# Attention and LoRA block on 8 cores: the stores of rotated q and k and the loads that stack them, with other shapes and another order

**Profiler page.** How to read it: one execution, slowest core, us unless ns; L and a number is a source line. 1 busy time by engine, 2 the same in 40 slices (tenths; PEclk the granted TensorE clock), 3 DMA queues, 4 the chain that set the end, 5 groups by cost and what they waited for, 6 DMA issues and landing times.

```text
span 426.0 us, 6292 instructions; the slowest of 8 cores (414.5 to 426.0 us)
## 1 busy us (share of the span) xinstructions
PE 366.4 (86%) x2290; PEld 192.6 (45%) x2290; DVE 293.2 (69%) x541; ACT 210.9 (50%) x338; POOL 137.6 (32%) x142
## 2 busy tenths in 40 slices
PE   0789988535998994899999999999999899879896
PEld 0677866313653341333333443343433233358684
DVE  4675995452888984768888878878978631429852
ACT  1542223210127753465866666956756767411751
POOL 1745969790014022002612113923024240300000
PEclk9898999685999998889999999999999999969969
DMA  8911233243323377122233224133101123700001
GB/s 200 328 63 42 82 103 114 96 88 124 115 69 85 106 242 204 48 59 81 78 101 85 85 95 124 56 86 116 52 5 53 55 97 54 195 3 0 2 1 49
DMA packets 21491, 38.79 MB, mean 91 GB/s; under 512 B 4564, under 2 KB 11220, under 8 KB 21460
## 3 DMA queue, kind: packets, MB, share of 16 engines
q1 hardware_dynamic: 18804, 36.16, 28.8%
q10 hardware_dynamic: 2656, 2.23, 1.6%
HBM read 27.64 MB, written 10.60 MB: 90 GB/s over the span
## 4 chain that ended last, share of the span: by engine, by line
PE 60%; DMA 8%; ACT 5%; DVE 4%; issue 3%; SPq 2%; POOL 1%; ACTq 0%
PE bank L1113 16%; PE bank_pair L1096 13%; PE bank L207 11%; DMA out_by_group<-out_raw 3%; DMA k_parts<-w_in 3%; PE bank L214 2%; DVE row_max L239 2%; ACT probs L1042 2%; DMA k_stack<-k_parts 2%; PE bank_pair L70 2%; PE bank_pair L72 2%; PE bank_pair L71 2%; PE bank L70 1%; ACT out_raw L947 1%; SPq L123 1%
## 5 line engine op out<-in xcount | busy, mean ns | idle before, releaser
L1042 ACT ACTIVATE probs<-bank_pair 128x1024 f32<-128x1024 f32 (+1 forms) x192 | 147.6, 811 | 81.3 <-PE bank_pair L1096 80.6
L239 DVE TENSOR_REDUCE row_max<-bank 128x1 f32<-128x384 f32 (+3 forms) x152 | 91.4, 636 | 25.9 <-PE bank L214 24.7
L1096 PE MATMUL bank_pair<-q_stack,k_stack 98*128 98x512 bf16 (+3 forms) x384 | 93.8, 331 | 8.3 <-DMA q_stack<-neg_rows 4.8
L1004 POOL TENSOR_SCALAR_AFFINE_SELECT probs<-probs 128x512 f32<-128x512 f32 x64 | 42.5, 664 | 172.3 <-ACT probs L1042 172.3
L207 PE MATMUL bank<-k_stack,q_stack 96*128 96x512 bf16 (+3 forms) x330 | 91.4, 334 | 1.1 <-ACT out_raw L947 0.6
L1113 PE MATMUL bank<-probs,v_group 128*32 128x512 f32 (+3 forms) x768 | 83.2, 506 | 5.3 <-ACT out_raw L947 5.3
L239 DVE TENSOR_REDUCE row_max_early_keys<-bank 128x1 f32<-128x512 f32 x112 | 71.2, 684 | 14.2 <-PE bank L207 14.1
L1096 PEld LDWEIGHTS bank_pair<-q_stack,k_stack 98*128 98x128 bf16 x384 | 30.4, 98 | 59.0 <-ACT probs L1042 26.6
L207 PEld LDWEIGHTS bank<-k_stack,q_stack 96*128 96x128 bf16 x330 | 30.4, 98 | 49.1 <-DVE row_max_early_keys L239 13.9
L214 PE MATMUL bank<-causal,ident_b 128*128 128x128 bf16 (+2 forms) x152 | 37.1, 244 | 0.0
L1113 PEld LDWEIGHTS bank<-probs,v_group 128*32 128x32 f32 x768 | 15.7, 109 | 32.2 <-issue 17.2
(11 more groups left out here) (210 smaller groups left out, 521.6 us busy)
## 6 DMA issues: line engine op xcount, KB each, us to landing
out_by_group<-out_raw SPq DMA_DIRECT2D x7, 512.0 KB, 4.9
w_in<-in_w_in SPq DMA_DIRECT2D x12, 256.0 KB, 8.8
q_stack<-q_parts SPq DMA_DIRECT2D x16, 192.0 KB
k_stack<-k_parts SPq DMA_DIRECT2D x16, 192.0 KB
q_stack<-in_x SPq DMA_DIRECT2D x8, 256.0 KB, 7.5
q_stack<-q_parts SPq DMA_DIRECT2D x16, 128.0 KB
k_stack<-k_parts SPq DMA_DIRECT2D x16, 128.0 KB
values<-in_x SPq DMA_DIRECT2D x1, 2048.0 KB, 16.0
```

The costliest lines, as they stand in the source:

```text
L239: dve.reduce_max(to, bank[:, 0:heads * width].rearrange("p (h k) -> p h k", h=heads), AX.X).then_inc(s.s_taken, 1)
L1004: pool.affine_select(out=t, in_=t, compare_op=ALU.is_ge, fill=0.0, base=0, pattern=[[0, z.GH], [1, P]], channel_multiplier=-1).then_inc(s_ ...
L1042: act.activation(probs[step % RING][:, 2 * pair:2 * pair + 2, 0:w], st[pair][:, :, 0:w], ACT.Exp, scale=z.HD ** -0.5).then_inc(s_exp, 1)
L1096: mm = pe.matmul(st[pair][:, h % 2, 0:z.CT - q0(step)], ks[g % RING][0:z.ROWS + MP, kb // z.TT, h, kb % z.TT * P:(kb % z.TT + 1) * P], qs[ ...
```

**Timings so far.**

- time, median of 2 runs: 424.47 us (422.95 to 425.99)
- the profiled execution's own time: 427.68 us
- its span on the slowest core (core 4): 426.0 us
- spans of the 8 cores: 414.5 to 426.0 us
- mean granted TensorE clock of the cores: 0.908 to 0.963
- TensorE busy: 366.4 us (86%)
- VectorE busy: 293.2 us (69%)
- ScalarE busy: 210.9 us (50%)
- GpSimd busy: 137.6 us (32%)
- DMA: 38.79 MB, mean 91 GB/s

**Task.**

```python
def _L0_attn_ref(hidden_states, wq, wk, wv, wo):
    ...                                     # q, k, v = h @ wq, h @ wk, h @ wv; 32 heads of 16
    q = q * cos + _rotate_half(q) * sin
    k = k * cos + _rotate_half(k) * sin
    ...
    scores = jnp.einsum('bhqd,bhkd->bhqk', q, k) / jnp.sqrt(jnp.asarray(hd, q.dtype))
    causal = jnp.tril(jnp.ones((sl, sl), dtype=bool))
    scores = jnp.where(causal[None, None], scores, jnp.finfo(scores.dtype).min)
    attn = jax.nn.softmax(scores, axis=-1)
    out = jnp.einsum('bhqk,bhkd->bhqd', attn, v)
    ...
    return out @ wo

x = x + _L0_attn_ref(_layernorm(x, axis=-1), ...)     # x is (2, 1024, 512)
x = x + _L0_ffn_ref(_layernorm(x, axis=-1), ...)      # base product plus 8 experts of rank 64
```

**Change tried.** Before, a unit was stored by six DMAs, one for each part and half of a head; ScalarE issued the two of part 0 as soon as it was there, SyncE the two of part 1 and the two of part 2. The outermost dimension of each was the 4 groups. Now SyncE issues four DMAs for a unit, one per group, once the last part is ready; each has 32 rows outermost and 6 runs of 512 tokens within a row. In the loads of k a row was repeated with the number of copies (3, 2, 1) outermost; now the 16 rows are outermost and the copies within. The loads of q put their rows in the same new order, so the sum over the 96 rows is the same one. Last, the order on SyncE after unit 3's store was: load of group 0, second half; store of unit 4; load of group 1, first half; store of unit 5; load of group 1, second half. Now both loads come ahead of unit 4's store, and the last load ahead of unit 5's.

```diff
@@ Stacks.load
             sp.dma_start(s.q[par][row:row + z.HD * n, tc].rearrange("p h t -> p (h t)"),
-                         own_q[z.HD * part:z.HD * (part + n)]).then_inc(s.s_loaded[par][tc], DMA)
+                         own_q[z.HD * part:z.HD * (part + n)].rearrange("(n p) t -> p n t", p=z.HD)).then_inc(s.s_loaded[par][tc], DMA)
...
-            src = own_k[z.HD * part:z.HD * (part + 1)].rearrange("(a p) t -> a p t", a=1)
+            src = own_k[z.HD * part:z.HD * (part + 1)].rearrange("(p a) t -> p a t", a=1)
             sp.dma_start(s.k[par][row:row + z.HD * times, tc].rearrange("p h t -> p (h t)"),
-                         src.broadcast_to([times, z.HD, z.GH * z.CT])).then_inc(s.s_loaded[par][tc], DMA)
+                         src.broadcast_to([z.HD, times, z.GH * z.CT])).then_inc(s.s_loaded[par][tc], DMA)
@@ project_phase
-        def store_part(eng, n, part):
+        def store_unit(sp, n):
+            part3_done(sp, n)
             i, u = UNITS[n]
             to = stacks.parts["qk"[u // z.SG]]
-            g = i * z.G + u % z.SG * z.GH
-            for half in range(2):
-                dst = to[g:g + z.GH, part, half].rearrange("g e h t -> g (e h) t")
-                eng.dma_start(dst, parts[n % HOMES][:, part, half, :]).then_inc(s_put[n % HOMES], DMA)
+            first = i * z.G + u % z.SG * z.GH
+            for g in range(z.GH):
+                rows = parts[n % HOMES][g * GROUP_ROWS:(g + 1) * GROUP_ROWS]
+                sp.dma_start(to[first + g].rearrange("s f e h t -> (e h) (s f) t"),
+                             rows.rearrange("r s f t -> r (s f) t")).then_inc(s_put[n % HOMES], DMA)
...
-        def store_parts(sp, n):
-            sp.wait_ge(s_p2, n + 1)
-            store_part(sp, n, 1)
-            part3_done(sp, n)
-            store_part(sp, n, 2)
@@ the order on SyncE, project_phase
             for n in range(NU - 1):
-                store_parts(sp, n)
+                store_unit(sp, n)
             load_first_stacks(0, 0)
-            store_parts(sp, NU - 1)
+            store_unit(sp, NU - 1)
             load_first_stacks(0, 1)
-            store_parts(sp, NU)
             load_first_stacks(1, 0)
-            store_parts(sp, NU + 1)
+            store_unit(sp, NU)
             load_first_stacks(1, 1)
+            store_unit(sp, NU + 1)
@@ ScalarE, project_phase
-            def store_first_part(n):
-                act.wait_ge(s_p1, n + 1)
-                store_part(act, n, 0)
...
-                store_first_part(n)
@@ the order on SyncE, attention_phase
                     for tc in range(z.NC):
                         load_stacks(2, tc)
-                        store_parts(sp, 2 * z.NU - z.NC + tc)
+                        store_unit(sp, 2 * z.NU - z.NC + tc)
```

More of the change, by code:

```diff
@@ L460, in layer_kernel @@
         block = keep.enter_context(nc.Block())
-        store_parts = project_phase(nc, z, c, x, w_in, rope, stacks, row_max, values, block, sem)
+        store_unit = project_phase(nc, z, c, x, w_in, rope, stacks, row_max, values, block, sem)
         stacks.third(sb)
@@ L473, in layer_kernel @@
         attention_phase(nc, z, c, x, (w_o, down_t, w_org, up, wq, keys_t), stacks, row_max, values, finish, pairs, singles, block, sem,
-                        store_parts)
+                        store_unit)
         banks = [pair[:, n] for pair in pairs for n in range(2)] + [bank[:, :] for bank in singles]
@@ L547, in project_phase @@
         CUTS = z.KT * z.DC
+        GROUP_ROWS = P // z.GH
         EARLY_CUTS = CUTS // 8
@@ L595, in load_first_stacks @@
                 for n in range(NU // z.SG * tc, NU // z.SG * (tc + 1)):
-                    sp.wait_ge(s_put[n % HOMES], 6 * DMA * (n // HOMES + 1))
+                    sp.wait_ge(s_put[n % HOMES], z.GH * DMA * (n // HOMES + 1))
                 stacks.load(sp, g, tc)
@@ L704, in part1 @@
             def part1(n):
-                wait(act, s_put[n % HOMES], 6 * DMA * (n // HOMES))
+                wait(act, s_put[n % HOMES], z.GH * DMA * (n // HOMES))
                 if 2 <= n < HOMES:
@@ L896, in _, with attention_phase @@
             fill_maxima(MAX_CUTS[-1], row_max.before)
-    return store_parts
-def attention_phase(nc, z, c, x, weights, stacks, row_max, values, finish, st, singles, block, sem, store_parts):
+    return store_unit
+def attention_phase(nc, z, c, x, weights, stacks, row_max, values, finish, st, singles, block, sem, store_unit):
     STEPS = [(qc, kb) for qc in range(z.NC) for kb in range(z.TT * (qc + 1))]
@@ L956, in load_stacks @@
                     for n in range(z.NU, 2 * z.NU):
-                        sp.wait_ge(stacks.s_put[n % len(stacks.s_put)], 6 * DMA * (n // len(stacks.s_put) + 1))
+                        sp.wait_ge(stacks.s_put[n % len(stacks.s_put)], z.GH * DMA * (n // len(stacks.s_put) + 1))
                 last_reader = NS - 1 if tc else NS - 1 - z.TT
```

**Effect.** Change in run time: -7.0%.

| | before | changed |
|---|---|---|
| median of all timed runs | 427.85 us (10 runs) | 399.72 us (11 runs) |
| ratio of undisturbed runs | | 0.9304 (0.9251 to 0.9358) |
| profiled execution's own time | 427.68 us | 396.61 us |
| span of its slowest core | 426.0 us | 394.9 us |
| spans of the 8 cores | 414.5 to 426.0 us | 388.4 to 394.9 us |

The changed kernel is 7.0% faster (some of its single times lie above 405 us because the cores of one die, once of both, ran at a lower clock; the ratio leaves such runs out). The page of the changed kernel has the same work in it: it runs the same 2290 matmuls, their busy time is 8 us shorter as the mean granted clock of the slowest core rose from 0.940 to 0.978, and the bytes are the same to 0.01 MB.

The account below looks back on a forecast made before the run. TensorE was taken to bound the kernel nearly everywhere, but to stand still for data around the change. From 424.5 us: waits -17.4, half clock -3, VectorE +1.5, stretch from 160 to 185 us -3.6, about 402 us, range 394 to 411.

Parts of the forecast that it names:

- The transfers are confined to a few engines: Stores and k loads around TensorE's waits: DMA engines only a third busy, so transfers look confined to a few of sixteen.
- A unit's store and a half stack's load take 5 to 6 us each: Transfers for group 0's stacks: about 0.79 MB each, at 149 GB/s an estimated 5 to 6 us apiece.
- Both waits go, 17.4 us: TensorE's waits for group 0's first half (6.1 us) and second half (11.3 us) of stacks were both to vanish.
- 3 us of half clock: Matmuls after the idle stretches run at half clock, 0.51 after the first; worth 3 us in all by estimate.
- 1 to 2 us that VectorE gives back: At the first maxima VectorE may now set the pace, costing 1 to 2 us.
- The late stall: From 160 to 185 us TensorE is busy 17.4 of 25 us while transfers clog; better spread loads free 3 to 4 us.
- That discount: For the stretch from 160 to 185 us only 3 to 4 us were counted, since other cores lose less there.
- Storing late in one burst costs little: Unit stores: no part is stored before the last is ready; named as a counterweight, with both waits still expected to go.
- Slower through 1 KB pieces from one queue: Late burst stores take longer, second wait grows to some 20 us, later loads queue: about 435 us; slower by over 2%: 0.03.

**Why the prediction was right.**

The main cause: the stores of q and k and the repeating loads of k ran on a few of the 16 DMA engines, because the outermost dimension of each transfer was 4 (the groups) or 3 and 2 (the copies; the load of a single copy had its 16 rows outermost in both kernels). TensorE stood still for them, 17.4 us before the first row maxima and some more in the middle of attention. With 32 and 16 rows outermost most of the 16 engines share the work and both stalls are gone: the ratio is 0.9304 (0.9251 to 0.9358), the medians 427.85 and 399.72 us. 402 us were forecast, with a range of 394 to 411.

- *The transfers are confined to a few engines.* Right, and shown. While the store landed that the second half of the first stacks waits for (unit 3's), the DMA engines' mean busy share was 0.27, 4.3 of 16 (the prediction said a third), at 97 GB/s; in the changed kernel it is 0.73 over that store, and up to 0.91 at 210 GB/s in the loads and stores behind it. With six stores in the old shape but issued late and from SyncE, as in the changed kernel, the share was 0.26 at 94 GB/s and the kernel took 413.3 us. So the issuer, the burst and the order are not the cause. That a store is now four DMAs and no longer six was not parted from its shape. But in the loads the number of DMAs stayed at six for half a stack, and their new order of dimensions alone gave a ratio of 0.962; by this the outermost dimension is the cause. The Trainium skill, page "DMA: Bandwidth & Descriptors", section "Why a DMA increments its semaphore by 16 and not by 1", says that a DMA issued by SyncE or ScalarE runs on the largest number of engines, 16 at most, that divides the slowest dimension of both sides. For 4 groups against 128 partitions that is 4, and the 4.3 read here are near it.
- *A unit's store and a half stack's load take 5 to 6 us each.* Near. In the changed kernel the load could be issued 6.9 us after the first issue of unit 3's store (65.99 to 72.88 us). Before it was 24.3 us (65.52 to 89.78): the 13.84 us that the prediction gave the whole store are those of its last DMA, so the store was slower than it read. The last DMA of the load behind it fell from 7.58 to 2.67 us when the loads alone were changed.
- *Both waits go, 17.4 us, with 3 us of half clock, against 1 to 2 us that VectorE gives back: 18.9 us by the start of attention.* Right: it started 19.4 us earlier on the slowest core (126.78 to 107.37 us), and 17.5 to 22.0 us earlier over the eight. From 60 us to that mark TensorE's idle time fell from 18.9 to 3.0 us; its busy time fell from 47.9 to 44.4 us at a mean granted clock of 0.85 and 1.00, so the half clock was worth 3.5 us. VectorE gave back 1.6 us, two new waits of 0.8. Stores and loads each held half: with the loads alone changed the ratio was 0.962 and 10.3 of the 17.4 us of waiting stayed, with the stores alone 0.961 and 7.2 us stayed. The waits that they took away, 7.1 and 10.2 us, add up to the 17.4. Both together, in the old order, gave 0.935, so 6.5% against 3.8% and 3.9%; with intervals of about 1% on each this does not show whether the gains add up in full.
- *The late stall gives 3 to 4 us.* Here the size was off: attention became 10.4 us shorter between the same marks of the two slowest cores. The stall looks like a backlog. Before, SyncE issued the stores of the last two units in 7.2 and 6.9 us (now 2.4 each) and came to the weights only at 147.0 us (now 118.4), so weights, two half stacks of q and k and the first output were issued within 19 us, and the DMA share was 0.86 from 150 to 160 us and 0.72 in the 10 us behind. The row of maxima that TensorE wanted, 8 KB issued at 160.0 us, let it go on only at 170.1 us, and the output behind took 14.5 us to land (now the next DMA follows after 2.9 us). With the loads alone changed, SyncE came to the weights at 129.0 us and no core waited for maxima there; with the stores alone changed 3.0 us of that wait stayed. The forecast put 3.6 us on the stall because the other cores lose less there. That discount is the step that was wrong: on the slowest core nearly all of the loss went. Attention took 244.2 us there before and 233.8 us after; 7.0 of the 10.4 us are idle time of TensorE, and 3.3 us are busy time (229.0 to 225.7 us, clock 0.98 to 1.00). Two cores with less of this wait gained more than 3.6 us too, 6.1 and 7.5 us of attention (cores 6 and 7).
- *Storing late in one burst costs little.* Right in the changed kernel, where no wait for it is left. With the old shape it did hurt: there unit 2's store held back the first load, and TensorE waited 4.4 us for it where the kernel with only the loads changed, which stored parts as they came, had 1.7.
- *Slower through 1 KB pieces from one queue.* Did not come: SyncE issues a unit's four stores in 2.2 to 2.6 us, and over unit 3's store 182 GB/s are moved.
- *The order of the first loads of group 1* was not in the sum, and is worth nothing measurable: with it put back the ratio was 0.9347 (0.9266 to 0.9427).

**What to carry to other kernels.**

A narrow transfer also delays what is queued behind it (with the old loads ahead of it a wide store took 10.3 us, with the new ones 6.1), so look for later stalls on small transfers; they were part of the gain here. In a sum for the slowest core, count that core's stall whole.

**What was not expected of the hardware.**

A transfer of 8 KB, issued by ScalarE while SyncE was issuing the loads of a half stack, held TensorE until about 10 us later (160.0 to 170.1 us) in the kernel before, at a mean DMA share of 0.72 to 0.86 around it. With the old loads and the new stores waits of 3.0 us for such small transfers stayed, and 3.6 us with the new loads and the old six stores issued late from SyncE. With the new loads and the stores as they were, the first of them issued early by ScalarE, there was none, and none with both new. So the wait does not follow from narrow stores alone; what else it takes was not tested.
